# A decoder block on one core: which PSUM banks two interleaved attentions use

**Profile.** One profiled execution on the slowest core, in us unless ns is written; L12 is line 12 of the kernel. 1 busy time (PEld: TensorE's weight loads), 2 busy tenths in 40 slices (PEclk: granted clock), 3 DMA queues, 4 the chain that ended last, 5 costly groups with the idle time before them and its releaser, 6 DMA issues.

```text
span 838.0 us, 12777 instructions
## 1 busy us (share of the span) xinstructions
PE 729.7 (87%) x4663; PEld 485.1 (58%) x4663; DVE 485.7 (58%) x1130; ACT 348.9 (42%) x713; POOL 277.4 (33%) x284
## 2 busy tenths in 40 slices
PE   9779888997887999978779989779889899899995
PEld 4424333344643555865535558668778675788884
DVE  7688665546685644767656353556654345974422
ACT  4375344533414565222345641146564204742221
POOL 2120000007414233503841322346763234543221
PEclk9999999999889999979999999999999999999999
DMA  9940003020000000000000000330004431111104
GB/s 240 229 83 2 9 4 152 23 80 16 11 7 3 2 3 1 13 1 1 27 3 4 1 2 1 117 109 26 1 1 151 173 104 58 50 60 51 39 32 156
DMA packets 31261, 42.86 MB, mean 51 GB/s; under 512 B 3744, under 2 KB 22944, under 8 KB 30944
## 3 DMA queue, kind: packets, MB, share of 16 engines
q1 hardware_dynamic: 28080, 33.51, 13.7%
q0 software_dynamic: 2976, 8.17, 3.1%
q10 hardware_dynamic: 144, 0.36, 0.1%
HBM read 27.00 MB, written 14.63 MB: 50 GB/s over the span
## 4 chain that ended last, share of the span: by engine, by line
PE 59%; DVE 21%; ACT 7%; issue 5%; POOL 4%; DMA 2%; SPq 2%; DVEq 0%; ACTq 0%; POOLq 0%
DVE negmX L1314 6%; PE psK L1160 4%; PE psK L1049 4%; PE psA L891 3%; PE psS L835 2%; PE psS L1192 2%; PE psS L1194 2%; PE psS L1193 2%; PE psK L987 2%; PE psK L1031 2%; PE psS L987 2%; PE psS L832 2%; PE psS L767 2%; PE psS L1049 2%; PE psA L1049 2%
## 5 line engine op out<-in xcount | busy, mean ns | idle before, releaser
L1314 DVE TENSOR_REDUCE negmX<-psS 128x4 f32<-128x1024 f32 (+1 forms) x62 | 74.6, 1220 | 22.5 <-PE psS L835 21.7
L1793 ACT ACTIVATE PTX<-psS 128x1024 f32<-128x1024 f32 x66 | 66.1, 1035 | 27.6 <-PE psS L865 24.6
L2033 POOL TENSOR_TENSOR rc3Y<-sm3Y,neg 128x4 f32<-128x4 f32 x24 | 24.3, 1012 | 132.6 <-ACT P3Y L1873 126.8
L1873 ACT ACTIVATE P3Y<-psK,mx3Y 128x128 f32<-128x128 f32 x96 | 39.1, 420 | 69.8 <-DVE mx3Y L1494 69.8
L2025 POOL TENSOR_TENSOR rbY<-rbY,rope3s 128x512 f32<-128x512 f32 x30 | 38.5, 1282 | 71.5 <-ACT rbY L1861 71.4
L2013 POOL TENSOR_TENSOR rstd<-var,neghalf 128x2 f32<-128x2 f32 x8 | 5.6, 706 | 144.8 <-DVE var L1382 144.6
L2029 POOL TENSOR_TENSOR QK3Y<-raY,rbY 128x512 f32<-128x512 f32 x30 | 40.0, 1333 | 7.3 <-DVE raY L1477 3.3
L987 PE MATMUL psK<-nTY,wq 128*128 128x256 f32 x144 | 37.3, 410 | 4.2 <-DVE raY L1477 4.2
L2055 POOL DMA_INDIRECT xg<-xs_dram,gidx x23 | 27.5, 1196 | 39.9 <-DVE xel L1656 33.1
L835 PE MATMUL psS<-maskb,identb 128*128 128x256 bf16 (+1 forms) x156 | 39.2, 336 | 0.0
L2061 POOL DMA_INDIRECT y_dram<-ysb,yslot x23 | 23.6, 1027 | 41.5 <-ACT ysb L1923 37.2
(11 more groups left out here) (516 smaller groups left out, 1919.5 us busy)
## 6 DMA issues: line engine op xcount, KB each, us to landing
ew<-in_e SPq DMA_DIRECT2D x24, 512.0 KB, 7.0
xs_dram<-zrow SPq DMA_DIRECT2D x1, 8256.0 KB, 42.4
wq<-in_w3q SPq DMA_DIRECT2D x1, 2048.0 KB, 10.4
wo<-in_w3o SPq DMA_DIRECT2D x1, 2048.0 KB, 8.3
yg<-y_dram SPq DMA_DIRECT2D x8, 256.0 KB, 4.7
out<-acc SPq DMA_DIRECT2D x8, 128.0 KB, 1.7
xTsX<-in_xT SPq DMA_DIRECT2D x3, 256.0 KB, 3.8
xsX<-in_x SPq DMA_DIRECT2D x3, 256.0 KB, 2.6
```

Source lines behind the costliest of these rows:

```text
L1314: empty(v.tensor_reduce(fr(b).negm[:, half, t, :, s, j:j + pairs], two(banks.of(name)).rearrange("p (a j k) -> p a j k", a=2, j=pairs), AX ...
L1793: empty(a_.activation(F.PT[:, (3 * g + c) % PTN, :], two(banks.of(name)), ACT.Exp, scale=HD1 ** -0.5), name)
L1873: ins = a_.activation(S.P3[:, i, a, lo:hi], scores[:, lo:hi], ACT.Exp, bias=S.mx3[:, i, 2 * t + k:2 * t + k + 1], accum_out=S.sm3[:, i, 2 ...
```

**Starting point.**

| what | us |
|---|---|
| median of 3 runs | 839.51 (838.9 to 842.09) |
| the profiled execution | 839.72 |
| its span in the profile | 838.0 |
| PE busy | 729.7 (87%) |
| DVE busy | 485.7 (58%) |
| ACT busy | 348.9 (42%) |
| POOL busy | 277.4 (33%) |
| PE busy, 300 to 320 us | 19.62 |
| PE busy, 400 to 420 us | 14.60 |

**Reference program.**

```python
x = layernorm(x + diff_attention(x))        # 32 heads of 8: a1 - lam * a2, times v, times wo
x = layernorm(x + cross_attention(x, ctx))
h = x + attention(rmsnorm(x))               # 16 heads of 128, 4 key heads, rotation, causal
x = layernorm(h + moe(rmsnorm(h)))          # 8 experts, the best 2 of each token
```

```python
aw = a1 - lam_full * a2
attn = jnp.einsum('bhqk,bhkd->bhqd', aw, v) * (1.0 - LAMBDA_INIT)
...
scores = jnp.einsum('bqhd,bkhd->bhqk', q, k) / np.sqrt(HD)
probs = jax.nn.softmax(scores, axis=-1)
out = jnp.einsum('bhqk,bkhd->bqhd', probs, v).reshape(b, s, H * HD)
```

**Patch.** For batches 2 and 3 of the front, all steps that take one bank (`ctx`, `energy`, `pv`, `ot`, `at`, `wo`, `a2t`, `x1t`, `xm`) use bank 6 alone, where they went round banks 6 and 7. For batches 0 and 1 of the back, the ring of `t1`, `v3`, `p3`, `pv3`, `wo3`, `t2`, `lg` and `rank` is banks 4, 5 and 7, where it was 4 and 5; `s3` and `pt3` keep banks 4 and 5. The order of steps is the same.

```diff
     for kind, b, step, n in ORDER:
         if kind == "F":
+            ones = (6, 7) if b < 2 else (6,)
             if step == "proj":
...
         else:
             pairs = (0, 2)
             if b < B - 2:
-                work = (4, 5)
+                work = (4, 5, 7)
             elif step in ("wo3", "t2", "lg", "rank") and b == B - 1:
                 work = (0, 1, 2)
             else:
                 work = (4, 5, 6, 7) if b == B - 2 and (B - 1, "xm", 0) in banks.uses else (0, 1, 2, 3)
-            rounds = len(work) > 2 and (b, "s3", 0) in banks.uses
+            rounds = b >= B - 2 and (b, "s3", 0) in banks.uses
             if step in ("t1", "v3", "p3", "pv3", "t2", "rank"):
                 take(work[2:] if rounds and step in ("p3", "pv3") else work, 1, b, step, n)
             elif step == "s3":
...
             elif step == "pt3":
                 for a in range(2):
-                    take(work[-2:], 1, b, "pt3", 2 * n + a)
+                    take(work[-2:] if b >= B - 2 else (4, 5), 1, b, "pt3", 2 * n + a)
```

**Estimate beforehand.** TensorE was taken to set the time in the two joint attentions, where the change acts hardest. The terms summed as 839.5 + 12.3 + 1.4 + 1.0 - 3 - 2 = 849 us, 8 in 10 between 844 and 853.

**Outcome.** The kernel now needs 2.0% more time.

The changed kernel takes 859.53 us (median of 4 runs, 855.29 to 860.39), beside 840.65 us before: 1.0198 times as long, 95% interval 1.0159 to 1.0236. It is slower, and by about twice what was forecast.

A forecast was written before the change was run, and what follows sets the result against it.

The forecast's parts named there:

- the 3 us that the projections were to give back: Projections' waits for a bank, 4.0 us beside the last batch's maxima, should lose some 3 us; the rotation behind stays slow.
- The turning waits for the copy of the values: Joint attentions: with bank 6 alone, turning begins 0.88 us later, 7 pairs in each of 2 attentions, 12.3 us on path.
- The second attention's values in a ring of three: Second attention's scores: bank 7 saves 0.30 us, bank 4 costs 0.65 more, each twice per attention; 1.4 us lost in all.
- Early rounds absorb 2 us: First rounds of the joint attentions: VectorE's maxima already hold TensorE up and absorb some 2 us.
- Context projections in one bank, 0.5 us twice: Context projections, now in one bank, lose some 0.5 us twice, 1.0 us in the sum.

**Why the prediction was right and wrong.**

The measured cause: in the joint attentions, where TensorE has no slack, the change puts two results into one bank that follow one another on TensorE, so that the second waits for VectorE's copy of the first. This happens in two places. The turning behind the first attention's values waits 14 times, 11.4 us more than before; with this part of the change alone the kernel took 850.63 us (9.4 us slower), and the changed kernel with the turning moved away from the values fell to 851.29 us. The second attention's scores behind its values wait four times 0.8 us; with the values besides in a bank of their own the kernel took 841.79 us, which is the time before (842.03 us). These four waits are 3.1 us, and the joint attentions became 5.0 us shorter by the last step; why the time fell by 9.5 us is in part open. The direction was right; the time, 849 us with a range up to 853, was too low by 10. The step that failed is the 3 us that the projections were to give back.

- **The turning waits for the copy of the values, 14 times 0.88 us, 12.3 us on the path.** The mechanism was right and nearly the size. The waits are 0.81 us each, 11.4 us in all; the joint attentions grew by 9.9 us with this part alone, and the time by 9.4. Some 1.5 us of the waits were taken out of other waits.

  The Trainium skill, "PSUM — Partial Sum Buffer", in its summary of rules for kernel authors, says that while PSUM is read, a matmul that runs is to go to a different bank, or at least to a different quadrant. The traces agree, in what the kernel's own guard of whole banks makes of it: with two banks the turning ran during the 0.69 us copy, with one it began after it.

- **The second attention's values in a ring of three, 1.4 us lost.** The right mechanism, undersized. The forecast let bank 4 cost 0.65 us and bank 7 save 0.30 us, each twice in an attention. The traces have 0.76 and 0.29 us, but only one round of each attention in which bank 7 saves that much; in the other, a step of the maxima lies between values and scores, and the gain is 0.1 us. Without that round it makes 2.5 us. With the turning moved in both, the joint attentions of the kernel with this ring are 2.9 us longer than those with the old one (130.4 and 127.5 us), and giving the values bank 7 took 5.0 us off these stretches and 9.5 us off the time. The forecast did not ask what the simplest use of the third bank, values always in bank 7, would have given: that also removes the wait that the kernel before had in its rounds.

- **3 us given back by the projections.** This step failed: with all changed banks but those of the joint attention the kernel took 843.36 us, 2.1 us slower than before (interval 0.5 us faster to 4.5 us slower), not faster. In the changed kernel the stretch in which these waits lie, between the two joint attentions, is 3.9 us longer than before, in both of its profiles. The 4.0 us that TensorE waited, beside the maxima of the last batch, for a projection's bank did shrink, but TensorE only ran ahead into the next wait. PE's waits in that stretch of the changed kernel, 384 to 443 us:

```profile
PE psS L846 <- DVE mpartX L1327: 5.5, 1, 5.5
PE psK L1003 <- DVE raY L1478: 2.1, 1, 2.1
PE psA L988 <- DVE raY L1478: 1.7, 1, 1.7
```

  The projections' wait is 1.7 us now, but that for the packed maxima 5.5 (2.2 before), and that of the scores for the last projection 2.1 (1.4 before). Sum: 9.3 us after, 7.6 before. The pace is set behind TensorE: GpSimd sums one pair of heads after another, in two steps of 1.27 us, and these sums keep one distance from the kernel before, from first to last:

```profile
390.82 1.27 POOL L2025 TENSOR_TENSOR rbY<-rbY,rope3s 128x512 f32<-128x512 f32 x1 [12.66 <-ACT rbY L1861]
...
419.58 1.26 POOL L2029 TENSOR_TENSOR QK3Y<-raY,rbY 128x512 f32<-128x512 f32 x1
```

```profile
400.58 1.27 POOL L2026 TENSOR_TENSOR rbY<-rbY,rope3s 128x512 f32<-128x512 f32 x1 [13.04 <-ACT rbY L1862]
...
429.38 1.26 POOL L2030 TENSOR_TENSOR QK3Y<-raY,rbY 128x512 f32<-128x512 f32 x1
```

  They are 9.76 us behind the kernel before at the first of these lines and 9.80 us at the second, with TensorE's earlier projections in between: the third bank gained nothing there. The end of the idle time cost a little more. Before, and then after:

```profile
416.41 0.28 PE L845 MATMUL psS<-identb,mpartX 128*96 128x128 bf16 x2 [2.16 <-DVE mpartX L1326]
416.92 2.00 PE L987 MATMUL psK<-nTY,wq 128*128 128x256 f32 x8 [0.23 <-DVE raY L1477]
```

```profile
426.21 0.42 PE L846 MATMUL psS<-identb,mpartX 128*96 128x128 bf16 x2 [5.47 <-DVE mpartX L1327]
426.42 3.35 PE L988 MATMUL psK<-nTY,wq 128*128 128x256 f32 x8
```

  After 5.47 us of idling, these 8 matmuls took 3.35 us at a mean granted clock of 0.58, for most of that time at 1.2 GHz; before, after 2.16 us of idling, they took 2.00 us at 1.00, which is 2.4 GHz. They are the last projection, for which the scores wait. In a second profile of the changed kernel the same wait, 5.46 us, stood ahead of 3.40 us for the same eight. The Trainium skill, "TensorE: Matmul & The Clock Gate", Part 1, says that the clock gate follows how busy the array has been and falls to half rate when it is idle. The trace agrees: 0.58 of full speed behind the long wait, 1.00 behind the short one.

- **Early rounds absorb 2 us.** About 1.5 us at most: 9.9 us of stretch against 11.4 us of new waits. The waits that gave way were small ones, for VectorE's maxima, for ScalarE's exponentials and for a transfer. The largest one for the maxima, 0.8 us once in each joint attention, is the same before and after.

- **Context projections in one bank, 0.5 us twice.** Right, but sized at less than half. The second waits for the copy of the first, and so the energies behind come 0.93 us later in the first case and 1.31 us in the second, 2.2 us in all. The first figure is the same, to 0.01 us, in all five profiles with these banks. The second is less firm: 1.30 or 1.31 us in four of them and 0.92 in one, while the three profiles with the old banks differ by up to 0.6 us there.

In the sum: inside the joint attentions the forecast was 12.3 us for the turning and 1.4 for the values' ring, less 2 absorbed, 11.7 us; these stretches grew by 11.7 and 11.4 us in the two profiles of the changed kernel. Outside them it was 1 us lost and 3 given back, 2 us of gain; the two stretches ahead of the joint attentions grew by 6.5 and 6.7 us. That is where the forecast failed. The rest of the measured difference in the profiles, 2.4 and 1.6 us, lies in places whose length changes between executions without the change.

One end stays open. By the times, the turning's bank alone cost 9.4 us and everything outside the joint attentions 2.1 us, which leaves 7.4 of the 18.9 us. The values' ring is the only part left for them, yet in the joint attentions it accounts for 1.5 to 2.9 us. Each of the three differences has an interval of 2 to 4 us either way, so much of the 7.4 may be scatter; no run separates the two.

**What to carry to other kernels.**

Two results that stand next to each other on a busy TensorE must not share a bank; the price is the copy between them, in every round. A ring of three that shares two of its members with a neighbour gives part of the work a free bank and the other part a worse one, so walk the ring through the rounds before using it, or give the work that bank for good. A bank that removes a wait of TensorE gives time back only where TensorE sets the pace; if an engine behind it does, the wait is found again a few instructions later.

**What the runs showed of the hardware.**

Code that is the same in two kernels does not take the same time. The output projection of the last batch (48 matmuls) took 10.60 us in five of eight profiled executions and 12.96, 13.29 and 13.34 us in the other three, although neither its code nor its banks differ. The changed kernel itself had it both ways, 12.96 and 10.60 us. TensorE's granted clock during these matmuls was 1.00, which is 2.4 GHz, where they took 10.60 us, and 0.82, 0.79 and 0.79, a mean of stretches at 2.4 and at 1.2 GHz, where they took longer. TensorE had been about as busy before them: 6.69 of 10 us in the longer case of the changed kernel (680 to 690 us), 6.78 in the kernel before (660 to 670 us).

The start up to 170.19 us came out between 1.0 us shorter and 2.0 us longer. The granted clock of the first 170 us was 0.96 in the five profiles in which it took 169.2 to 170.2 us, and 0.94 or 0.95 in the three in which it took 171.8 to 172.1 us. Which of its two levels TensorE's clock had thus moved parts of one profile by 1 to 3 us, and differences of that size between two profiles are not to be read as the change's without a look at the clock there. In the joint attentions the clock was 1.00 in all eight profiles, and the two profiles of the changed kernel agree there to 0.3 us.
